# Projection and routing products of the attention units as four products 32 columns wide

## The chip, the cores and the metric

The kernel runs on one core of a Trainium2 chip. The metric is the time of one execution on the device, in microseconds. Every run stated here is of the same program on the same inputs.

## What is computed

A block of a transformer over 2048 tokens of 256 features: cross-attention with 16 heads of 16 features onto 1601 context rows, then a mixture of 8 experts in which each expert picks its 128 best tokens. Cut to what matters:

```python
x = x + xcond(layernorm(x), ctx, ctx, tau, delta, Wq, bq, Wk, bk, Wv, bv, Wo, bo)
x = x + ffn(layernorm(x), Wg, W1, b1, W2, b2)

def xcond(query, key, value, tau, delta, ...):
    q, k, v = heads(query @ Wq.T + bq), heads(key @ Wk.T + bk), heads(value @ Wv.T + bv)
    scores = (einsum('bhqd,bhkd->bhqk', q, k) * tau + delta) / sqrt(DK)
    x = einsum('bhqk,bhkd->bhqd', softmax(scores), v)
    return merged(x) @ Wo.T + bo                      # the projection

def ffn(x, Wg, W1, b1, W2, b2):
    logits = einsum('bsh,eh->bse', x, Wg)             # the routing
    G, I = top_k(swapaxes(softmax(logits), 1, 2), 128)
    out = gelu(x[I] @ W1 + b1) @ W2 + b2
    return zeros_like(x).at[I].add(G * out)
```

All inputs are float32.

## The kernel before, in words

The 2048 queries are cut into 4 blocks of 512 (`NB`, 4 tiles of 128 each) and the 16 heads into 4 groups of 4 (`G`, `HG`). One *unit* is one block and one group: 13 tiles of 128 keys, and for each of them four score products (one a head), four exponentials on ScalarE, and one product with the values. The scores of a unit are shifted by the row maxima, which come from an earlier pass over the same keys and queries: 32 products of maxima (`p1`, the first nine of them called `early`) are woven into the unit before, and VectorE reduces each.

TensorE's work in a unit is issued in an order written out by hand (`ORDER_PLAIN`, `ORDER_POST` and others): digits are scores, `P` is a product with the values, `u` takes the next *use* from a plan. A use writes one of two PSUM buffers `W`, in turn; VectorE reads it and frees it. So use n may start only once VectorE is done with use n - 2 (`ring`, the wait on `w_free`). VectorE goes through the uses in the same order.

The first unit of each block but the first also carries the tail of the block before (`POST`), as eight uses, two of each kind, a piece of two query tiles each: `turn` (transposes of the attention's output), `proj` (its product with `Wo`, which VectorE adds to the residual, line 1524, before it takes the statistics of the second layernorm), `xnT` (transposes of the normalised rows) and `route` (the product with `Wg`, of which VectorE takes the maximum and the difference, lines 1547 and 1549). `proj` and `route` are both written by `from_turned`: per tile two products (the two halves of the 256 features) that add up in PSUM, with the turned rows as stationary operand (128 columns) and the 256 columns of `Wo`, or the 8 of `Wg`, as moving operand. The order around them in a unit with the tail, from the plan: `... P u(p1) u(proj 0) 1 u(p1) 2 3 u(p1) ...`, `... 3 u(proj 1) 0 u(p1) ...`, `... u(early 1) u(route 0) 0 u(early 2) ...`, `u(early 4) u(route 1) 0 u(mT) ...`; `mT` turns the maxima into rows.

The last block's tail doesn't go this way: it has functions of its own (`project_tile`, line 1294, `route_tile`, line 1301), after the last unit.

Scores, maxima and value products are 32 columns wide: a product whose result has 128 rows is issued as four, one for each 32 columns of the stationary operand (`in_columns`, line 1126), and the value products of the four heads of a group go to the four places, too (`product_v`, line 1220). Scores and maxima are bfloat16, the value products, projection and routing are float32. Every product in the program is a weight load and a product in the trace; a float32 one leaves two records of each.

Of the kernel before, what the change touches and what calls it, by code (L numbers as in the profile page):

```python
# [21 lines left out]
P = 128  # L22
S, SK, D, H = 2048, 1601, 256, 16
DK = D // H
NC = D // P
# [8 lines left out]
HSLOT = P // HG  # L34
# [199 lines left out]
def build(nc, x, ctxT, wqT, wkT, wvT, woT, wgT, bq, bk, bv, bo, tau, fside, w1, b1, w2, b2, out):  # L234
    with ExitStack() as ctx:
        def sb(name, shape, dt=F32):
            return ctx.enter_context(nc.sbuf_tensor(name, shape, dt))
# [19 lines left out]
        turned = sb("turned", [P, NC, QB])  # L257
# [761 lines left out]
        def _(pe):  # L1019
# [100 lines left out]
                return W[(parity + k) % 2]  # L1120


            def in_columns(place, weights, moving):

                for lo in range(0, P, HSLOT):
                    ins = pe.matmul(place[lo:lo + HSLOT, :], weights[:, lo:lo + HSLOT], moving, start=True, stop=True)  # L1126
                return ins

            def maxima(b, g, k, w, columns=True):

                hh, t, half = k // (TB * 2), k // 2 % TB, k % 2
                lo, n = HALF[half]
                if k == 0 and isinstance(b, int) and (b, g) == (0, 0):
                    pe.wait_ge(q_first, 16 * NPROD)
                elif k == 0:
                    pe.wait_ge(q_loaded[g], affine(b, 16 * NPROD, 0 if g == 0 else 16 * NPROD))
                    if b == 0:
                        pe.wait_ge(k_loaded[g], 16 * NPROD)
                for c in range(2):
                    queries = q_st[0:R_MAX, g, hh, t * P:(t + 1) * P]  # L1140
                    keys = k_st[0:R_MAX, g * HG + hh, lo + c * n:lo + (c + 1) * n]
                    if columns:
                        ins = in_columns(w[:, c, 0:n], queries, keys)
                    else:
                        ins = pe.matmul(w[:, c, 0:n], queries, keys, start=True, stop=True)  # L1145
                ins.then_inc(w_ready, 1)
# [21 lines left out]
            def from_turned(weights, cols, first, n, w):  # L1168

                for t in range(n):  # L1170
                    for c in range(NC):
                        ins = pe.matmul(w[:, 0, t * cols:(t + 1) * cols], turned[:, c, (first + t) * P:(first + t + 1) * P],  # L1172
                                        weights[:, c, :], start=c == 0, stop=c == NC - 1)
                ins.then_inc(w_ready, 1)


# [2 lines left out]
            def ring_use(kind, k, b, g, base, parity, n, order):  # L1179

                if kind == "turn":
                    pe.wait_ge(w_free, base + order.index(("aT", 0)) + 1)
                elif kind in NEEDS:
                    pe.wait_ge(w_free, base + order.index((NEEDS[kind], k)) + 1)
                w = ring(base, parity, n)
                if kind == "p1":
                    maxima(*following(b, g), k, w)
                elif kind == "early":
                    maxima(*following(*following(b, g)), k, w)
                elif kind == "mT":  # L1190
                    turn_max(*following(b, g), w)
                elif kind == "aT":
                    turn_attn(*before(b, g), w)
                elif kind == "turn":
                    turn_rows(attn, *piece_tiles(b - 1, k), w)
                elif kind == "proj":
                    from_turned(wo_sb, D, *piece_tiles(b - 1, k), w)
                elif kind == "xnT":
                    pe.wait_ge(xn2_ready, piece_count(b - 1, k))
                    turn_rows(xn, *piece_tiles(b - 1, k), w)  # L1200
                else:
                    from_turned(wg_sb, E, *piece_tiles(b - 1, k), w)

            def scores(b, g, s, hh, first):
                n = s * HG + hh
                if n == 0:
                    pe.wait_ge(m_loaded, unit(b, g, 16, 16))
                read = last_user(n, ST_PLACE)
                if read >= 0 or not first:
                    pe.wait_ge(exp_done, unit(b, g, QK_UNIT, read + 1))  # L1210
                in_columns(st[:, ST_PLACE[n], :], k_st[0:R_ALL, g * HG + hh, s * P:(s + 1) * P], q_st[0:R_ALL, g, hh, :]) \
                    .then_inc(st_ready, 1)
# [63 lines left out]
            for t in range(TB):  # L1276
                ins = pe.transpose(aT_ps[:, t * P:(t + 1) * P], pv_sb[:, t * P:(t + 1) * P], ident[:, :])  # L1277
# [43 lines left out]
            with pe.Fori(0, BITS // DIGIT) as i:  # L1321
                for t in range(NT):
                    if t in REACHED_FROM:
                        pe.wait_ge(reached_ready, affine(i, len(REACHED_FROM), REACHED_FROM.index(t) + 1))
                    ins = pe.matmul(W[0][:, 0, 0:LEVELS * E], ones_bf[:, :], reached[:, :, t, :],  # L1325
                                    start=t == 0, stop=t == NT - 1)
# [6 lines left out]
            for t in range(NT - 1):  # L1333
                pe.matmul(rank[:, :, t + 1:NT, :], ones_bf[:, :],
                          mask[:, :, t, :].unsqueeze(2).broadcast_to([P, 2, NT - 1 - t, E]),
                          start=False, stop=t == NT - 2)
            pe.matmul(W[1][:, 0, 0:NT * E], ones_bf[:, :], mask[:, 0, :, :].rearrange("p t e -> p (t e)"),
                      start=True, stop=True).then_inc(rank_ready, 1)
# [487 lines left out]
```

## Time and profile before

| | |
|---|---|
| three runs | 793.88, 796.33, 796.87 us; median 796.33 |
| the profiled execution | 796.34 us, its span 794.6 us |
| TensorE products (PE) | 757.5 us busy, 95% of the span |
| TensorE weight loads (PEld) | 391.2 us, 49% |
| VectorE (DVE) | 614.1 us, 77% |
| ScalarE (ACT) | 513.9 us, 65% |
| GpSimd (POOL) | 93.7 us, 12% |
| mean granted TensorE clock | 0.987 of full |

The span runs from the first to the last instruction; the profiled execution's own time has 1.7 us more around it. Busy time of TensorE counts products from their start to a modelled end, and products overlap, so that the distance from one start to the next is a better measure of what a product holds the engine for than its length. Times in the rows are microseconds from the span's start.

### The profile page before, as it was taken

To read this page: it belongs to the slowest core of one execution; us is meant where nothing else is said; L and a number is where in the kernel's file an instruction comes from. 1 tells how busy PE (TensorE), PEld (TensorE's weight loads), DVE (VectorE), ACT (ScalarE), POOL (GpSimd) and SP (SyncE) were. 2 spreads that over 40 slices of the span, in tenths; PEclk is the share of its full clock that TensorE was granted. 3 is DMA by queue.
4 is the path that set the end of the run, shared out by engine and by line. 5 is a ranking of instruction groups with operands and counts; after the bars stand their busy time and mean duration, and the time that the engine had idled before them with its cause. 6 is when DMAs were issued, how large, how long until landed. Compare 5 with 4: busy or idle time off the path is not lost.

```text
span 794.6 us, 23592 instructions
## 1 busy us (share of the span) xinstructions
PE 757.5 (95%) x10293; PEld 391.2 (49%) x10293; DVE 614.1 (77%) x903; ACT 513.9 (65%) x987; POOL 93.7 (12%) x109
## 2 busy tenths in 40 slices
PE   7789999999999999999999999999999989888996
PEld 5444344444444544444454444444544423777995
DVE  4597998889998898989888988898888800776440
ACT  3463677777777778787677777776678797201321
POOL 4366400000001000000000000001000000202452
PEclk9899999999999999999999999999999999999999
DMA  8445815000001000000010000000000002970121
GB/s 280 118 116 134 200 47 189 20 5 23 3 22 55 22 3 22 2 22 7 18 54 23 2 22 22 2 22 28 30 2 3 2 2 77 380 285 21 34 35 20
DMA packets 33917, 47.17 MB, mean 59 GB/s; under 512 B 4153, under 2 KB 28434, under 8 KB 33402
## 3 DMA queue, kind: packets, MB, share of 16 engines
q1 hardware_dynamic: 30234, 40.51, 16.5%
q0 software_dynamic: 1728, 2.38, 1.8%
q10 hardware_dynamic: 1856, 2.82, 1.1%
q8 instruction: 79, 1.29, 0.7%
q14 instruction: 20, 0.16, 0.1%
HBM read 33.58 MB, written 9.93 MB: 55 GB/s over the span
## 4 chain that ended last, share of the span: by engine, by line
PE 85%; DVE 6%; ACT 3%; issue 2%; DMA 2%; ACTq 1%; POOL 1%; DVEq 0%; POOLq 0%
PE psum L1126 43%; PE psum L1220 22%; PE psum L1367 4%; PE psum L1382 3%; DVE mx L1491 2%; PE psum L1172 2%; ACT p_ring L945 2%; PE psum L1050 2%; PE psum L1145 1%; DMA x_res<-in_x 1%; PE psum L1159 1%; PE psum L1165 1%; PE psum L1067 1%; DVE p_ring L1707 1%; PE psum L1325 1%
## 5 line engine op out<-in xcount | busy, mean ns | idle before, releaser
L945 ACT ACTIVATE p_ring<-psum 128x512 f32<-128x512 f32 x832 | 442.0, 602 | 140.8 <-PE psum L1126 138.5
L1491 DVE TENSOR_REDUCE mx<-psum 128x1 f32<-128x802 f32 (+1 forms) x512 | 486.1, 987 | 52.2 <-PE psum L1126 36.0
L1126 PE MATMUL psum<-q_st,k_st 101*32 101x512 bf16 x3328 | 276.5, 381 | 5.7 <-ACT p_ring L945 5.2
L1126 PE MATMUL psum<-k_st,q_st 99*32 99x401 bf16 (+1 forms) x3824 | 247.7, 335 | 1.5 <-DVE mx L1491 0.8
L1220 PE MATMUL psum<-p_ring,v_sb 128*32 128x512 f32 x1664 | 216.5, 593 | 0.0
L1126 PEld LDWEIGHTS psum<-k_st,q_st 99*32 99x32 bf16 x3824 | 94.1, 96 | 147.8 <-DVE mx L1491 57.3
L1126 PEld LDWEIGHTS psum<-q_st,k_st 101*32 101x32 bf16 x3328 | 88.6, 96 | 144.6 <-ACT p_ring L945 102.8
L1010 ACT ACTIVATE hT<-psum,b_sb 128x128 f32<-128x128 f32 x64 | 17.5, 380 | 81.4 <-PE psum L1367 81.4
L1220 PEld LDWEIGHTS psum<-p_ring,v_sb 128*32 128x32 f32 x1664 | 50.0, 110 | 26.1 <-ACT pv_sb L928 3.2
L759 POOL TENSOR_TENSOR ve<-mv,eps_sb 128x2 f32<-128x2 f32 x6 | 1.2, 194 | 456.9 <-DVE mv L1540 456.9
L1033 PE MATMUL psum<-ident 128*128 128x128 f32 x236 | 33.8, 298 | 2.4 <-POOL ident L657 1.9
L1033 PEld LDWEIGHTS psum<-ident 128*128 128x128 f32 x236 | 30.7, 208 | 3.4 <-POOL ident L657 1.9
L1145 PE MATMUL psum<-k_st,q_st 99*128 99x401 bf16 (+1 forms) x68 | 17.8, 354 | 7.4 <-issue 5.3
L812 POOL DMA_INDIRECT out_x<-pv_sb,token x8 | 19.8, 2474 | 27.5 <-DVE pv_sb L1769 27.5
L1769 DVE SCALAR_TENSOR_TENSOR pv_sb<-psum,gate,v_sb 128x256 f32<-128x256 f32 x8 | 3.9, 484 | 23.9 <-PE psum L1382 23.9
L1514 DVE RECIPROCAL rden<-psum 128x16 f32<-128x16 f32 x15 | 3.9, 257 | 17.7 <-PE psum L1159 17.7
L767 POOL TENSOR_TENSOR rstd<-ve,half_pow 128x1 f32<-128x1 f32 x4 | 2.2, 546 | 126.4 <-DVE ve L1654 126.4
L1635 DVE RECIPROCAL rden<-psum 128x16 f32<-128x16 f32 x1 | 0.3, 258 | 21.8 <-PE psum L1277 21.8
L1050 PE MATMUL psum<-wslot,turned 128*128 128x512 f32 x32 | 16.3, 594 | 0.3 <-issue 0.3
L874 ACT ACTIVATE p_ring<-p_ring 128x1024 bf16<-128x1024 f32 (+2 forms) x9 | 7.9, 888 | 13.3 <-POOL p_ring L677 11.2
L1145 PEld LDWEIGHTS psum<-k_st,q_st 99*128 99x128 bf16 x68 | 5.5, 101 | 21.5 <-DVE mx L1491 10.6
L798 POOL DMA_INDIRECT x_res<-xn_rows,token x8 | 10.0, 1252 | 42.7 <-DVE token L1747 42.7
(175 smaller groups left out, 543.3 us busy)
## 6 DMA issues: line engine op xcount, KB each, us to landing
k_st<-in_w SPq DMA_DIRECT2D x6, 1024.0 KB, 11.5
q_st<-qparts SPq DMA_DIRECT2D x84, 64.0 KB, 2.3
wslot<-in_w SPq DMA_DIRECT2D x4, 1024.0 KB, 10.3
k_st<-kparts SPq DMA_DIRECT2D x18, 208.0 KB, 4.5
qparts<-p_ring SPq DMA_DIRECT2D x6, 384.0 KB, 4.1
out_x<-x_res SPq DMA_DIRECT2D x4, 512.0 KB, 3.0
xn_rows<-xn SPq DMA_DIRECT2D x4, 512.0 KB, 3.3
q_st<-in_w SPq DMA_DIRECT2D x2, 1024.0 KB, 14.4
```

Source lines behind the costliest of these rows:

```text
L812: pool.indirect_dma_start(out=out[:, :], out_offset=bass.IndirectOffsetOnAxis(ap=token[:, e:e + 1], axis=0), in_=y_sb[e % 2], in_offset=No ...
L945: act.activation(p_ring[:, p_place(g, s), hh, :], st[:, ST_PLACE[n], :], ACT.Exp).then_inc(exp_done, 1)
L1010: ins = act.activation(hT[:, e % 2, f, :], W[e % 2][:, f // 4, (f % 4) * P:(f % 4 + 1) * P], ACT.Gelu_apprx_tanh, bias=b1_sb[:, e, f:f + 1])
L1033: pe.matmul(place[:, 0:P], ident[:, :], ident[:, :], start=True, stop=True)
L1050: ins = pe.matmul(w[:, k, 0:take], weights[:, c, m * P:(m + 1) * P], rows[:, c, lo + k * QB:lo + k * QB + take], start=c == 0, stop=c == N ...
L1126: ins = pe.matmul(place[lo:lo + HSLOT, :], weights[:, lo:lo + HSLOT], moving, start=True, stop=True)
L1145: ins = pe.matmul(w[:, c, 0:n], queries, keys, start=True, stop=True)
L1172: ins = pe.matmul(w[:, 0, t * cols:(t + 1) * cols], turned[:, c, (first + t) * P:(first + t + 1) * P], weights[:, c, :], start=c == 0, sto ...
L1220: ins = pe.matmul(pv[hh * HSLOT:(hh + 1) * HSLOT, :], v_sb[:, s, g * HG + hh, :], p_ring[:, p_place(g, s), hh, :], start=s == 0, stop=s == ...
L1367: ins = pe.matmul(W[e % 2][:, f // 4, (f % 4) * P:(f % 4 + 1) * P], w1_sb[e][:, c, f * P:(f + 1) * P], exT[e % 2][:, c, :], start=c == 0, ...
L1382: ins = pe.matmul(y_ps[e % 2], hT[:, e % 2, f, :], w2_sb[e][:, f, :], start=f == 0, stop=f == NF - 1)
L1491: dve.tensor_reduce(mx[:, t * HG + hh, half:half + 1], w[:, :, 0:HALF[half][1]], AX.XY, ALU.max) \
```

## The change

`in_columns` takes the `start` and `stop` flags of an accumulation as arguments, with the former values as default, and `from_turned` calls it in place of a product 128 columns wide:

```diff
-            def in_columns(place, weights, moving):
+            def in_columns(place, weights, moving, start=True, stop=True):
 
                 for lo in range(0, P, HSLOT):
-                    ins = pe.matmul(place[lo:lo + HSLOT, :], weights[:, lo:lo + HSLOT], moving, start=True, stop=True)
+                    ins = pe.matmul(place[lo:lo + HSLOT, :], weights[:, lo:lo + HSLOT], moving, start=start, stop=stop)
                 return ins
...
             def from_turned(weights, cols, first, n, w):
                 for t in range(n):
                     for c in range(NC):
-                        ins = pe.matmul(w[:, 0, t * cols:(t + 1) * cols], turned[:, c, (first + t) * P:(first + t + 1) * P],
-                                        weights[:, c, :], start=c == 0, stop=c == NC - 1)
+                        ins = in_columns(w[:, 0, t * cols:(t + 1) * cols], turned[:, c, (first + t) * P:(first + t + 1) * P],
+                                         weights[:, c, :], start=c == 0, stop=c == NC - 1)
                 ins.then_inc(w_ready, 1)
```

The semaphore that tells VectorE of the result is raised by the last of the products, as before. Transposes, the turned maxima and the tail of the last block stay as they are.

## Rows read from the trace of the kernel before

**Rows 1.** The page: busy time by engine, and the chain that ended last.
```profile
PE 757.5 (95%) x10293; PEld 391.2 (49%) x10293; DVE 614.1 (77%) x903; ACT 513.9 (65%) x987; POOL 93.7 (12%) x109
...
PE 85%; DVE 6%; ACT 3%; issue 2%; DMA 2%; ACTq 1%; POOL 1%; DVEq 0%; POOLq 0%
```

**Rows 2.** Windows (length; busy, (instructions) of PE, PEld, DVE, ACT, POOL): plain units, tail unit.
```profile
190.00:230.00 40.00, 39.98 (x658) 16.80 (x648) 36.36 (x44) 30.95 (x59) 0.00 (x0) 1.00 0.07 21
230.00:268.00 38.00, 37.50 (x513) 19.57 (x509) 31.80 (x51) 25.74 (x50) 2.58 (x8) 1.00 0.09 31
```

**Rows 3.** Grouped lines of TensorE: the changed line, and the token lists' products.
```profile
L1172 PE MATMUL psum<-wo_sb,turned 128*128 128x256 f32 x48 | 11.9, 390 | 0.0
...
L1172 PE MATMUL psum<-wg_sb,turned 128*128 128x8 f32 x48 | 6.3, 257 | 0.0
...
L1347 PE MATMUL psum<-p_ring,turned 128*128 128x5 bf16 x64 | 2.2, 166 | 0.0
```

**Rows 4.** Timeline (start, length, engine, line, what) around both projection pieces of one block.
```profile
237.61 0.99 DVE L1491 TENSOR_REDUCE mx<-psum 128x1 f32<-128x800 f32 x1 [0.21 <-PE psum L1126]
...
238.71 1.59 PEld L1172 LDWEIGHTS psum<-wo_sb,turned 128*128 128x128 f32 x8 [0.36 <-DVE mx L1491]
...
240.64 0.40 PE L1126 MATMUL psum<-q_st,k_st 101*32 101x512 bf16 x4
...
240.75 0.69 DVE L1524 TENSOR_TENSOR x_res<-psum,x_res 128x512 f32<-128x512 f32 x1 [0.94 <-PE psum L1172]
...
242.21 1.03 PE L1220 MATMUL psum<-p_ring,v_sb 128*32 128x512 f32 x8
...
243.00 0.98 DVE L1491 TENSOR_REDUCE mx<-psum 128x1 f32<-128x802 f32 x1
243.07 0.39 PE L1126 MATMUL psum<-q_st,k_st 101*32 101x512 bf16 x4
...
244.17 1.99 PE L1172 MATMUL psum<-wo_sb,turned 128*128 128x256 f32 x8
...
246.09 0.40 PE L1126 MATMUL psum<-q_st,k_st 101*32 101x512 bf16 x4
```

**Rows 5.** Windows: two stretches behind the projection pieces, columns as in rows 2.
```profile
240.75:245.01 4.26, 4.26 (x64) 2.18 (x60) 4.26 (x8) 3.64 (x7) 0.72 (x2) 1.00 0.00 0
246.54:250.80 4.26, 4.00 (x68) 1.57 (x60) 4.26 (x9) 4.19 (x8) 0.98 (x3) 1.00 0.36 123
```

**Rows 6.** Timeline: VectorE's maxima before the transposes of that unit.
```profile
252.86 2.79 DVE L1491 TENSOR_REDUCE mx<-psum 128x1 f32<-128x800 f32 x3 [0.21 <-PE psum L1126]
```

**Rows 7.** Timeline around the first routing piece, then behind the second one.
```profile
258.79 0.97 PEld L1172 LDWEIGHTS psum<-wg_sb,turned 128*128 128x128 f32 x8 [0.37 <-DVE mx L1491]
...
258.89 0.99 DVE L1491 TENSOR_REDUCE mx<-psum 128x1 f32<-128x800 f32 x1 [0.21 <-PE psum L1126]
...
259.78 0.40 PE L1126 MATMUL psum<-q_st,k_st 101*32 101x512 bf16 x4
...
259.93 0.18 PEld L1126 LDWEIGHTS psum<-k_st,q_st 99*32 99x32 bf16 x8
260.01 0.52 PE L1126 MATMUL psum<-k_st,q_st 99*32 99x401 bf16 x8
...
260.35 0.60 PE L1126 MATMUL psum<-q_st,k_st 101*32 101x512 bf16 x8
...
262.78 0.99 DVE L1491 TENSOR_REDUCE mx<-psum 128x1 f32<-128x802 f32 x1 [0.31 <-PE psum L1126]
...
263.82 0.20 PEld L1152 LDWEIGHTS psum<-ident_bf,m_parts 128*8 128x8 bf16 x3
263.87 0.28 PE L1152 MATMUL psum<-ident_bf,m_parts 128*8 128x128 bf16 x2
```

**Rows 8.** Timeline: the last value product, which had waited: loads, and its second set.
```profile
670.41 0.16 PEld L1220 LDWEIGHTS psum<-p_ring,v_sb 128*32 128x32 f32 x8 [0.75 <-ACT p_ring L945]
...
670.87 0.61 PE L1220 MATMUL psum<-p_ring,v_sb 128*32 128x512 f32 x4
```

## The prediction

> **What bounds the kernel now.** I read the page first: TensorE is busy 95% of the span, and 85% of the chain that ended last is TensorE's, VectorE 6%, ScalarE 3% [rows 1]. Time that TensorE saves in the attention units can therefore reach the end, as long as no other engine sets the place where it is saved. Then I read the windows. An ordinary attention unit leaves VectorE about a tenth and ScalarE over a fifth of its time idle while TensorE has none; in a unit that also carries the tail of the query block before, TensorE idles 0.5 us in 38, and that is the only kind of unit in which the changed line runs [rows 2]. The grouped lines give its size: 48 records for the projection, 48 for the routing, 11.9 and 6.3 us busy [rows 3]. A float32 product leaves two records, so 48 is 3 blocks x 2 pieces x 2 tiles x 2 chunks x 2 records: six projection pieces and six routing pieces in the run, eight records each, with the last block not among them. So 18 us is all that the edit touches. What decides is the timeline around one piece of each kind: what it costs from its neighbours' view, and which engine releases what stands behind it.
>
> **The change, part by part.** Each product 128 columns wide becomes four that are 32 wide, at the four column places. Per piece 8 records of product and 8 of load become 32 and 32; over twelve pieces that adds 576 TensorE instructions. No wait, no DMA, no buffer and no order changes; the semaphore is still raised by the last product.
>
> Projection, today. The loads of the first piece start at 238.71 and the next score product starts at 240.64: 1.93 us. In the second piece the product starts at 244.17 and the next score at 246.09: 1.92 us [rows 4]. What streaming alone would take is shown by the kernel's own 32-wide float32 products, those of the values: four side by side, two records each, 512 columns, hold TensorE from 242.21 to 243.07 [rows 4]. That is 0.43 us per set of four records, so 0.215 us for 256 columns, and 8 sets take 1.72 us. The missing 0.20 us of each piece is what a change of width costs: the load that nothing covers, and the gap before the first 32-wide score.
>
> Projection, after. The 32-wide form has an uncovered first load too. Where a value product had to wait, its load started at 670.41 and its second set at 670.87: 0.46 us against the usual 0.43, so 0.03 us [rows 8]. The first piece then runs 238.71 + 0.03 + 1.72 = 240.46, where the next score starts at 240.64 today: 0.18 us won on TensorE. Its start can't move: VectorE's maximum, begun at 237.61 and 0.99 long, frees the buffer at 238.60, and the 0.11 us to the load is the release [rows 4]. VectorE wins less: the last set starts at 238.74 + 7 x 0.215 = 240.25, such a product ends 0.38 to 0.39 us later [rows 3], so the residual sum starts about 240.67 where it starts at 240.75 [rows 4], 0.08 us earlier. VectorE is then busy without a break until 245.01 [rows 5], so this 0.08 is what the second piece inherits: the maximum that frees its buffer ends at 243.98 [rows 4], in future at 243.90. With 0.11 us of release, 0.03 of load and 1.72 of streaming the next score starts at 245.76 in place of 246.09: **0.33 us** for both pieces together, since the second piece also loses the 0.08 us by which its start lies behind that release today.
>
> Does the 0.33 last? ScalarE begins its next exponentials when that score arrives and is busy 4.19 of the next 4.26 us [rows 5], so it moves as a whole; VectorE's run of maxima at 252.86 has waited for TensorE just before [rows 6] and moves too. DMAs, loads of queries and the vector chain hang on the same signals and shift along. I count all 0.33.
>
> Routing, today: load at 258.79, next score at 259.78, 0.99 us [rows 7]. The products are 8 columns wide, so it is a row of loads, not of streams. After, I have two ends. If the four places load at once, each set costs one exposed 32-wide load, 0.03 us [rows 8]: 8 x 0.03 = 0.25 us. If the short products are passed on one by one as fast as in the scores, where 8 take from 260.01 to 260.35, 0.042 us each [rows 7], it is 32 x 0.042 = 1.34 us. The nearest row is that of the token lists, also 5 columns on a load of its own: 64 products in four runs are busy 2.2 us [rows 3], 0.55 us a run of 16, of which 0.166 is the last product's own length, so 0.026 us each: 32 x 0.026 = 0.82 us. I take 0.82 + 0.03, 0.14 us less than now, and the choice hardly matters, because what follows doesn't hang on TensorE. The first score behind the routing is followed by a product for maxima that needs the buffer of the maximum that VectorE began at 258.89; that ends at 259.88 whatever the routing does. Its loads start at 259.93 and it streams at 260.01 [rows 7]. Freed of the score before it, it could stream at about 259.95: **0.06 us** won, not 0.14 or 0.74. The second routing piece is the same picture: the maximum begun at 262.78 ends at 263.77, the row of maxima loads at 263.82 and streams at 263.87 [rows 7]; **0.03 us** at most. The logits gain nothing either, being next on VectorE only after these maxima. The chain of waits hides this, since TensorE's score and VectorE's release end within hundredths of each other and the chain names TensorE. What is late next is thus VectorE's release, and TensorE idles there.
>
> **Sum.** (0.33 + 0.06 + 0.03) x 3 blocks = 1.26 us. The profiled execution took 796.34 us (span 794.6), the median of the runs is 796.33, so both give **795.1 us**, 0.16% faster. A difference under 0.5%, here 4 us, can't be told from no change.
>
> **Rivals.**
> (a) The cost of changing width stays: 32-wide loads of float32 delay every set by the 0.03 us of [rows 8] instead of the first alone, 7 x 0.03 = 0.21 us per piece: 0.33 + 0.09 - 0.42 leaves nothing. For it: no row shows four float32 sets of 256 columns in a row. Against: in the value product the second set's load is covered, 0.86 us for two sets [rows 4]. Time 796.3.
> (b) The routing's gain gets through: VectorE's release is no wall, because earlier scores let the rest of the unit close up. Then each of six pieces gives 0.99 - 0.25 = 0.74 us, 4.4 in all, with 1.0 of the projection: 5.4, so 790.9. For it: the chain names TensorE without a break there, and ScalarE idles. Against: the two releases in [rows 7].
> (c) Slower: the passing on of short products binds in the routing piece. It decides from 0.031 us per product (0.99 / 32) and both engines pay, since the logits come late as well. At 0.042 us the next score starts at 258.79 + 0.03 + 1.34 = 260.16 instead of 259.78, so 0.37 us lost per piece: (2 x 0.37 - 0.33) x 3 = 1.2 us, 797.6. For it: four times the instructions for the same work. Against: 0.026 us per list product [rows 3].
> (d) Slower still: TensorE's sequencer is itself what paces the unit. In an ordinary unit 658 products pass in 40 us, 0.061 us each [rows 2], and I have read that as streaming; were it the sequencer's limit, a piece of either kind would take 32 x 0.061 = 1.95 us and the load. The first projection piece would end at 240.69 (0.05 lost), the second 0.03 later than today, each routing piece 0.99 later: 2.06 x 3 = 6.2 us, 802.5. For it: the average of every ordinary unit lies near that figure. Against: 0.042 us in the run of scores and 0.026 in the lists [rows 3, 7], and that the streams of an ordinary unit fill its time by themselves. The Trainium skill states the rule behind it ("TensorE: Matmul & The Clock Gate", section "Wait — 56ns, not 53.3ns?"): with hardware decode off, the sequencer spends about 62 ns on every matmul, which binds once the array's work per matmul is shorter. By that rule 32 x 0.062 = 1.98 us would be an estimate of a piece; the short runs of this trace that go faster don't agree with it.
>
> **How the numbers follow.** Forecast 0.60, (a) 0.16, (b) 0.09, (c) 0.10, (d) 0.05. The forecast's own range is 794.3 to 795.7. The three runs lie 3 us apart, so 792.0 to 798.0 holds the forecast, (a), (c) and that spread, and leaves out (b) and (d). Faster by over 0.5% (below 792.3) is most of (b): 0.08. Slower by over 0.5% (above 800.3) is (d) and a little of (c) that comes out dearer: 0.06. Within: 0.86.
>
> **What would show it.** The changed line with 192 product records of each kind, 32 columns wide; a projection piece 1.75 us from first load to next score; the scores behind it starting with no gap; a routing piece under 0.99 us; behind each routing piece some tenths of TensorE idle that end on VectorE's maximum; units with the tail 0.4 us shorter and all others unchanged. I am wrong if the routing piece takes longer than now, if those units shorten by a microsecond or more, or if another kind of unit changes.

## The result and the profile after

The changed kernel takes 793.84 us (median of 22 runs, 791.76 to 795.49), the kernel before 796.0 us (median of 22 runs beside them, 793.04 to 797.2). The ratio is 0.9978, with a 95% interval of 0.9968 to 0.9987: 1.0 to 2.5 us faster, which is under the 0.5% that counts as a difference here. (The ratio is that of the means and stands for 1.8 us; the medians differ by 2.2.) The forecast was 795.1 us and no change that can be told: the time lies within the 792.0 to 798.0 us given for that, but 0.5 us under the forecast's own range, 794.3 to 795.7. The profiled execution took 792.38 us, its span 790.7 us.

The page after, busy time by engine and the chain that ended last:

```profile
PE 751.4 (95%) x10581; PEld 383.2 (48%) x10581; DVE 612.9 (78%) x903; ACT 514.4 (65%) x987; POOL 93.8 (12%) x109
...
PE 83%; DVE 7%; ACT 3%; DMA 3%; issue 3%; ACTq 1%; POOL 1%; DVEq 0%; POOLq 0%
```

Against [rows 1], TensorE has 288 more products and 288 more loads, together the 576 instructions worked out in the prediction, and is 6.1 us less busy. The span is only 3.9 us shorter. VectorE's and ScalarE's busy times are the same within 1.2 us. So TensorE gained time that didn't reach the end, and the question is where it went.

The lines of the changed products (engine, operation, count: shortest, median and longest in ns, first and last start, forms):

```profile
L1126 PEld LDWEIGHTS psum<-wo_sb,turned x192: 106/110/110, 237.0 to 545.3; 128*32 128x32 f32 x192
L1126 PE MATMUL psum<-wo_sb,turned x192: 376/379/403, 237.1 to 545.5; 128*32 128x256 f32 x192
L1126 PE MATMUL psum<-wg_sb,turned x192: 169/176/197, 256.8 to 562.4; 128*32 128x8 f32 x192
```

In place of 48 records of each kind [rows 3] there are 192, 32 columns wide, and they are recorded under line 1126 now, the line of the helper.

**One unit with a tail.** I measure a unit from the start of one copy of the value sums to the start of the next (line 928, one in each unit). The windows of the first such unit, columns as in [rows 2], of the kernel before:

```profile
230.06:274.16 44.10, 43.60 (x616) 22.54 (x612) 37.04 (x58) 30.41 (x59) 2.58 (x8) 1.00 0.10 33
```

and of the changed kernel:

```profile
228.38:272.04 43.66, 42.18 (x711) 20.67 (x708) 36.67 (x58) 30.57 (x59) 2.59 (x8) 1.00 0.11 35
```

TensorE's busy time falls by 1.42 us, the unit by 0.44 us. The other 0.98 us is idle time: 0.50 us before, 1.48 us after. The three units with a tail measure 44.11 us each before, and 43.67, 43.66 and 43.68 after; the ordinary ones keep their 35.43 to 35.45 and 36.23 to 36.25 us in both kernels. So the units give 1.32 us in all.

**The projection pieces.** The timeline of the changed kernel around both (start, length, engine, line, what, idle time before and what ended it):

```profile
237.03 1.48 PEld L1126 LDWEIGHTS psum<-wo_sb,turned 128*32 128x32 f32 x32 [0.36 <-DVE mx L1491]
...
238.79 0.43 PE L1126 MATMUL psum<-q_st,k_st 101*32 101x512 bf16 x4
...
239.06 0.69 DVE L1524 TENSOR_TENSOR x_res<-psum,x_res 128x512 f32<-128x512 f32 x1 [0.93 <-PE psum L1126]
...
242.31 1.48 PEld L1126 LDWEIGHTS psum<-wo_sb,turned 128*32 128x32 f32 x32 [0.39 <-DVE mx L1491]
...
244.07 0.43 PE L1126 MATMUL psum<-q_st,k_st 101*32 101x512 bf16 x4
```

From first load to next score a piece holds TensorE for 238.79 - 237.03 = 1.76 us, and 244.07 - 242.31 = 1.76 us the second time, against 1.93 and 1.92 us in [rows 4]. VectorE's release sets the start of the piece before and after; only the second piece of the kernel before starts 0.08 us later than that, as the prediction read it, and in the changed kernel it no longer does.

**The routing pieces.** The same view around both of them:

```profile
256.78 0.34 PEld L1126 LDWEIGHTS psum<-wg_sb,turned 128*32 128x32 f32 x29 [0.36 <-DVE mx L1491]
...
256.88 0.99 DVE L1491 TENSOR_REDUCE mx<-psum 128x1 f32<-128x800 f32 x1 [0.21 <-PE psum L1126]
...
257.05 0.38 PE L1126 MATMUL psum<-q_st,k_st 101*32 101x512 bf16 x1
257.06 0.19 PE L1126 MATMUL psum<-wg_sb,turned 128*32 128x8 f32 x3
...
257.92 0.53 PE L1126 MATMUL psum<-k_st,q_st 99*32 99x401 bf16 x8 [0.45 <-DVE mx L1491]
...
260.70 0.99 DVE L1491 TENSOR_REDUCE mx<-psum 128x1 f32<-128x802 f32 x1 [0.31 <-PE psum L1126]
...
261.75 0.28 PE L1152 MATMUL psum<-ident_bf,m_parts 128*8 128x128 bf16 x2 [0.54 <-DVE mx L1491]
261.81 0.17 DVE L1549 TENSOR_TENSOR lg<-psum,lg_max 128x16 f32<-128x16 f32 x1
261.81 0.10 PEld L1126 LDWEIGHTS psum<-q_st,k_st 101*32 101x32 bf16 x3
261.81 0.40 PE L1126 MATMUL psum<-q_st,k_st 101*32 101x512 bf16 x3
261.86 0.28 PE L1152 MATMUL psum<-ident_bf,m_parts 128*8 128x128 bf16 x2
```

The first score behind the piece starts 257.05 - 256.78 = 0.27 us after the piece's first load, where it was 0.99 us [rows 7]. That score is the quarter of one place; the last three products of the piece start just behind it in the other places. But the next product for maxima has to wait for the maximum that runs from 256.88 to 257.87, so TensorE stands idle for 0.45 us; behind the second piece it is 0.54 us. Those two waits, 0.99 us together, are the idle time that the change added to the window.

**What lies outside these units.** The medians differ by 2.2 us and the units give 1.32. In the two profiled executions the rest is at the ends of the run. The copies of the value sums before:

```profile
L928 ACT ACTIVATE pv_sb<-psum x16: 592/592/597, 123.0 to 671.5; 128x512 f32<-128x512 f32 x16
```

and after:

```profile
L928 ACT ACTIVATE pv_sb<-psum x16: 589/591/598, 121.3 to 668.6; 128x512 f32<-128x512 f32 x16
```

The first comes 1.7 us earlier, although no changed instruction has run by then (the first starts at 237.0 us). The windows show a difference of clock there (the number behind POOL is the granted TensorE clock, of full speed), before:

```profile
70.00:80.00 10.00, 7.78 (x42) 4.94 (x40) 5.10 (x12) 3.58 (x5) 8.55 (x8) 0.83 0.48 114
...
720.00:732.00 12.00, 9.84 (x95) 9.44 (x94) 6.17 (x15) 1.33 (x6) 3.41 (x3) 0.86 0.07 22
```

and after:

```profile
70.00:80.00 10.00, 7.57 (x62) 4.20 (x61) 6.79 (x14) 4.96 (x8) 8.55 (x8) 1.00 0.49 118
...
720.00:732.00 12.00, 10.00 (x119) 9.59 (x120) 7.60 (x17) 2.82 (x11) 1.90 (x2) 1.00 0.12 34
```

Before, part of each stretch ran at the lower level, 1.2 GHz, and after, all of it at 2.4 GHz. That doesn't belong to one kernel: with the same instructions up to that point, the stretch to the first copy took anything from 121.4 to 124.2 us in the runs below. One run that has the changed products (the routing twice) shows 123.1 us and 0.83 in the first stretch, like the kernel before, and the kernel before has timed runs at a mean clock of 0.993, as high as any of the changed one. A straight line of time against mean granted clock, with one slope and an offset for each kernel, through 70 timed runs (29 of the kernel before, 34 of the changed one and 7 of a third one below) gives 0.35 us for a thousandth of the clock, and at equal clock the changed kernel lies 1.4 us under the one before (95%: 1.0 to 1.8). The 1.32 us of the units lies within that. The remainder goes with the clock, whose mean was 0.9898 in the changed kernel's runs and 0.9878 in those of the kernel before, which by that line is 0.7 us; why it differs is open.

### The profile page after: what moved, and what is told of

Read it like the earlier page. It is cut to its first block, busy times and chain, and to the rows that moved or that the text cites. A ratio compares the mean times of both kernels' runs of the same rounds, so it can differ in the third digit from the quotient of the medians.

```text
span 790.7 us, 24168 instructions
## 1 busy us (share of the span) xinstructions
PE 751.4 (95%) x10581; PEld 383.2 (48%) x10581; DVE 612.9 (78%) x903; ACT 514.4 (65%) x987; POOL 93.8 (12%) x109
## 4 chain that ended last, share of the span: by engine, by line
PE 83%; DVE 7%; ACT 3%; DMA 3%; issue 3%; ACTq 1%; POOL 1%; DVEq 0%; POOLq 0%
PE psum L1126 45%; PE psum L1220 22%; PE psum L1382 3%; PE psum L1367 3%; DVE mx L1491 3%; ACT p_ring L945 2%; PE psum L1050 2%; PE psum L1145 1%; DMA x_res<-in_x 1%; PE psum L1159 1%; DMA x_res<-xn_rows,token 1%; PE psum L1165 1%; DVE p_ring L1707 1%; PE psum L1325 1%; PE psum L1067 1%
```

## The experiments

One theory stood behind all of them, the prediction's: the projection gains what the change of width cost it, and the routing gains next to nothing, because VectorE's release of a buffer is what the next product waits for. The rival was that the two aren't separate, or that the routing's shorter piece reaches the end in another place. As single runs scatter by 4 us, most verdicts rest on the length of the units with a tail, which repeats within 0.03 us.

| kernel | three units with a tail, us | time, us (runs) |
|---|---|---|
| before | 44.11, 44.11, 44.11 | 796.0 (22) |
| changed | 43.67, 43.66, 43.68 | 793.84 (22) |
| projection alone | 43.78, 43.77, 43.77 | 792.01 (1) |
| routing alone | 43.99, 44.00, 43.99 | 794.56 (1) |
| changed, one score ahead | 43.45, 43.44, 43.45 | 794.61 (1) |
| changed, score and values ahead | 43.19, 43.19, 43.19 | 791.49 (7) |
| before, the same order | 44.53, 44.53, 44.52 | 797.72 (1) |
| two products 64 wide | 43.93, 43.92, 43.93 | 795.65 (1) |
| changed, routing twice | 43.66, 43.67, 43.69 | 793.43 (1) |
| changed again | 43.67, 43.67, 43.67 | 793.74 (12) |

### Each half alone

The projection alone is 32 wide, the routing 128 wide as before:

```diff
-                        ins = in_columns(w[:, 0, t * cols:(t + 1) * cols], turned[:, c, (first + t) * P:(first + t + 1) * P],
-                                         weights[:, c, :], start=c == 0, stop=c == NC - 1)
+                        put = in_columns if cols == D else pe.matmul
+                        ins = put(w[:, 0, t * cols:(t + 1) * cols], turned[:, c, (first + t) * P:(first + t + 1) * P],
+                                  weights[:, c, :], start=c == 0, stop=c == NC - 1)
```

> Projection 32 wide, routing left 128 wide. The distance between two copies of the value sums marks a unit with tail: 44.11 us before, 43.67 with the whole change. Theory (the projection gives 0.33 us a unit, the routing about 0.1, because VectorE's release stands behind it): 43.78 us, so three quarters of the whole change. Rival (the gain is that of the routing pieces, which fell from 0.99 to 0.28 us): near 44.1.

The other half has the routing alone 32 wide:

```diff
-                        put = in_columns if cols == D else pe.matmul
+                        put = in_columns if cols == E else pe.matmul
```

> Routing 32 wide, projection left 128 wide. Theory: units with tail of 44.00 us, 0.11 under before, although each routing piece is 0.7 us shorter; TensorE then idles about half a microsecond behind each piece, ended by VectorE's maximum. Rival (the routing carries the gain): about 43.7 us or less.

Measured: 43.78, 43.77 and 43.77 us with the projection alone, 43.99 to 44.00 us with the routing alone. The projection gives 0.33 to 0.34 us of a unit and the routing 0.11 to 0.12 us, together the 0.44 us of the whole change: the parts add up. The windows of the unit tell the same from TensorE's side. Projection alone:

```profile
228.54:272.32 43.78, 43.28 (x664) 22.50 (x660) 36.85 (x58) 30.42 (x59) 2.58 (x8) 1.00 0.10 34
```

Routing alone:

```profile
228.79:272.78 43.99, 42.51 (x664) 20.70 (x660) 36.87 (x58) 30.56 (x59) 2.58 (x8) 1.00 0.10 33
```

With the projection alone, TensorE's idle time is 0.50 us, as before the change; with the routing alone it is 1.48 us, as after. The routing is the whole source of the idle time: it takes 1.09 us from TensorE's busy time and shortens the unit by about a tenth of that.

### Filling the idle time: one score ahead

If TensorE idles behind the routing pieces because the next use isn't released, work that needs no release can stand ahead of that use. In the order of the units with a tail (step 10 of 13) the next score goes ahead of the product for maxima that waits behind the first routing piece:

```diff
-              "0u12u3 0uPu1uPu23u 01u23uPuu 0u12uP3uu 0u12u3Pu 01uPu23").split()
+              "0u12u3 0uPu1uPu23u 01u23uPuu 01u2uP3uu 0u12u3Pu 01uPu23").split()
```

> The changed kernel with one score product moved ahead of the maxima product that waits for VectorE behind the first routing piece (key tile 10: 0 u 1 2 u P 3 u u becomes 0 1 u 2 u P 3 u u). Theory (TensorE idles there only for lack of work in its order): 0.21 us of score fits into the idle 0.45 us, units with tail of 43.3 to 43.5 us. Rival (VectorE's own work paces this stretch, whatever TensorE does): 43.67 us as now.

Measured: 43.45, 43.44, 43.45 us, 0.22 us less than the changed kernel. The window of the first unit, and from its timeline the product for maxima behind the score that was put ahead:

```profile
229.90:273.35 43.45, 42.29 (x712) 20.55 (x708) 36.68 (x58) 30.57 (x60) 2.58 (x8) 1.00 0.11 34
```

```profile
259.45 0.53 PE L1126 MATMUL psum<-k_st,q_st 99*32 99x401 bf16 x8 [0.23 <-DVE mx L1491]
```

The wait has shrunk from 0.45 to 0.23 us. The idle time is recoverable, and by an order alone.

### Filling both places

Besides the score, a product with the values (`P`) goes ahead of the turned maxima behind the second routing piece:

```diff
-              "0u12u3 0uPu1uPu23u 01u23uPuu 0u12uP3uu 0u12u3Pu 01uPu23").split()
+              "0u12u3 0uPu1uPu23u 01u23uPuu 01u2uP3uu 0Pu12u3u 01uPu23").split()
```

> As the one before, and behind the second routing piece the value product of the key tile (0.86 us) moved ahead of the turned maxima (0 u 1 2 u 3 P u becomes 0 P u 1 2 u 3 u). Theory: 0.45 to 0.55 us of idle time filled behind the second piece, at the price of the turned maxima about 0.1 to 0.3 later; units with tail of 42.9 to 43.3 us, the run 1.2 to 2.3 us under the changed kernel, 791.5 to 792.6 us if that is 793.84. Rival (VectorE paces the stretch): 43.67 us and no gain; second rival (the turned maxima come too late for the next unit, whose scores need them): 43.7 us or more, with the loss at the start of the next unit.

Measured: 43.19 us in all three units, 0.48 us less than the changed kernel and 0.92 us less than the one before. The time is 791.49 us (median of 7 runs, 790.44 to 793.8) beside 795.99 us of the kernel before; the ratio is 0.9958 (0.9942 to 0.9973). At equal clock, by the line above, it lies 2.8 us under the kernel before (2.2 to 3.5), and 3 x 0.92 is 2.76. This is the fastest version in the table. The window of its first unit:

```profile
228.69:271.88 43.19, 42.29 (x712) 19.90 (x708) 36.55 (x58) 30.46 (x59) 2.58 (x8) 1.00 0.11 35
```

Its timeline around both places:

```profile
258.23 0.53 PE L1126 MATMUL psum<-k_st,q_st 99*32 99x401 bf16 x8 [0.23 <-DVE mx L1491]
...
260.80 0.99 DVE L1491 TENSOR_REDUCE mx<-psum 128x1 f32<-128x802 f32 x1
...
261.31 1.07 PE L1220 MATMUL psum<-p_ring,v_sb 128*32 128x512 f32 x8
...
261.84 0.08 PEld L1152 LDWEIGHTS psum<-ident_bf,m_parts 128*8 128x8 bf16 x1 [0.37 <-DVE mx L1491]
...
262.17 0.27 PE L1152 MATMUL psum<-ident_bf,m_parts 128*8 128x128 bf16 x2
...
262.60 0.68 DVE L1509 CAST m_rows<-psum 8x512 bf16<-8x512 f32 x1 [0.51 <-PE psum L1152]
```

The wait behind the first piece is 0.23 us, as with the score alone. Behind the second, the value product fills the wait, and its price can be read as well: the turned maxima are released and loaded at 261.84 us but start at 262.17, when the value product is through, and VectorE waits 0.51 us for them. The price is smaller than what is won; that VectorE has slack in the unit (36.55 us busy of 43.19) is the likely reason, but no run isolates it.

### The same order in the kernel before

Is that gain one of the order, or one that the change made possible? The last order, with the 128-wide products:

> The kernel before (both products 128 wide) with the order of the run with score and value product ahead. Theory: TensorE has no idle time behind a wide routing piece, so there is nothing to fill, and the turned maxima only come later: units with tail of 44.0 to 44.3 us against 44.11. Rival (the order is better by itself, whatever the width): 43.6 us, 0.5 under before.

The diff is the one above, put on the kernel before. Measured: 44.53, 44.53 and 44.52 us. The expectation of 44.0 to 44.3 us missed by 0.22 us: the loss was to be 0.2 us at most and is 0.42 us. The timeline behind the second routing piece:

```profile
264.04 0.99 DVE L1491 TENSOR_REDUCE mx<-psum 128x1 f32<-128x802 f32 x1
...
265.05 0.40 PE L1126 MATMUL psum<-q_st,k_st 101*32 101x512 bf16 x4
...
265.28 1.03 PE L1220 MATMUL psum<-p_ring,v_sb 128*32 128x512 f32 x8
...
266.14 0.27 PE L1152 MATMUL psum<-ident_bf,m_parts 128*8 128x128 bf16 x2
...
266.56 0.68 DVE L1509 CAST m_rows<-psum 8x512 bf16<-8x512 f32 x1 [1.02 <-PE psum L1152]
```

With the wide routing the score behind it starts at 265.05 us, just as VectorE's maximum ends (264.04 + 0.99 = 265.03), so there is no idle time for the value product to go into, and all of it delays the turned maxima: they start 266.14 - 264.04 = 2.10 us after the maximum before them began, against 263.87 - 262.78 = 1.09 us in [rows 7], and VectorE waits 1.02 us. The score ahead of the first place has a price too: the second routing piece starts 32.74 us into the unit, against 32.60 in the kernel before, so up to 0.14 of the 0.42 us can come from there. The same edit of the order is worth -0.48 us a unit in the changed kernel and +0.42 us in the one before: the room that the change made in the routing is what the order uses.

### Half the width

Two products 64 wide in place of four:

```diff
-                        ins = in_columns(w[:, 0, t * cols:(t + 1) * cols], turned[:, c, (first + t) * P:(first + t + 1) * P],
-                                         weights[:, c, :], start=c == 0, stop=c == NC - 1)
+                        for lo in range(0, P, 64):
+                            ins = pe.matmul(w[lo:lo + 64, 0, t * cols:(t + 1) * cols],
+                                            turned[:, c, (first + t) * P + lo:(first + t) * P + lo + 64],
+                                            weights[:, c, :], start=c == 0, stop=c == NC - 1)
```

> Projection and routing as two products 64 wide, side by side. The question is what the 0.2 us of a wide piece are: the uncovered load, or the change of width itself. Theory (any change of width between neighbours costs the same gap on the way in and out, and only the load is halved): a projection piece of 1.85 to 1.90 us from first load to next score, a routing piece of 0.55 to 0.75 us, units of 43.85 to 43.95 us. Rival (only products over all 128 columns wait for the array; two places are as good as four): a projection piece of 1.76 to 1.80 us, units of 43.65 to 43.75 us.

Measured: 43.93, 43.92, 43.93 us. The timeline of the second projection piece and the first routing piece:

```profile
243.87 1.49 PEld L1173 LDWEIGHTS psum<-wo_sb,turned 128*64 128x64 f32 x16 [0.42 <-DVE mx L1493]
...
245.43 0.39 PE L1173 MATMUL psum<-wo_sb,turned 128*64 128x256 f32 x2
245.75 0.40 PE L1126 MATMUL psum<-q_st,k_st 101*32 101x512 bf16 x4
...
258.45 0.58 PEld L1173 LDWEIGHTS psum<-wg_sb,turned 128*64 128x64 f32 x16 [0.37 <-DVE mx L1493]
...
259.05 0.40 PE L1126 MATMUL psum<-q_st,k_st 101*32 101x512 bf16 x4
```

This projection piece holds TensorE for 1.88 us, 0.12 us more than at 32 columns and 0.04 us less than at 128, with the same streaming; the first one takes 1.91 us, a little over the expected range. The last products of the second piece (in narrow windows of the timeline, so that they stand apart from the others) show where the cost lies. The kernel before:

```profile
245.78 0.38 PE L1172 MATMUL psum<-wo_sb,turned 128*128 128x256 f32 x1
```

The changed kernel:

```profile
243.85 0.43 PE L1126 MATMUL psum<-wo_sb,turned 128*32 128x256 f32 x4
```

On the way out, the next score starts 0.31 us behind the last product at 128 columns (246.09 in [rows 4]), 0.32 us behind the last pair at 64, and 0.22 us behind the last set at 32 (244.07 above), which is the time of streaming alone. On the way in, the second set starts 0.29 to 0.32 us behind the first at 128 columns, 0.24 to 0.27 at 64 and 0.22 to 0.24 at 32, by the starts in the traces; all sets between are 0.21 to 0.22 us apart at every width. So most of what the change won in the projection is that the width is now the same as in the scores around it, and not that it is smaller: half the width keeps the whole cost on the way out. The Trainium skill states it as a rule ("TensorEngine Tiling (Array Packing)", section "Key Properties"): changing the tiling mode, and not just the tile, drains TensorE. The trace agrees, and puts 0.12 to 0.15 us on a piece that changes mode in and out at 64 columns.

### The routing twice

Whether the routing's length counts at all is tested by doubling it:

```diff
-                for t in range(n):
-                    for c in range(NC):
-                        ins = in_columns(
+                for _ in range(2 if cols == E else 1):
+                    for t in range(n):
+                        for c in range(NC):
+                            ins = in_columns(
```

> The changed kernel with all products of a routing piece issued twice, the second time over the first: 64 in place of 32, some 0.25 to 0.3 us more per piece. Theory (VectorE's release ends later than TensorE's work there, by half a microsecond): units with tail stay within 0.05 us of 43.67, and the idle time behind the pieces shrinks by as much as they grow. Rival (TensorE paces the stretch, as the chain of waits of the kernel before says): 44.2 us.

Measured: 43.66, 43.67, 43.69 us, the changed kernel's own. The timeline around the first routing piece:

```profile
258.58 0.63 PEld L1126 LDWEIGHTS psum<-wg_sb,turned 128*32 128x32 f32 x63 [0.37 <-DVE mx L1492]
...
259.13 0.38 PE L1126 MATMUL psum<-q_st,k_st 101*32 101x512 bf16 x1
...
259.73 0.53 PE L1126 MATMUL psum<-k_st,q_st 99*32 99x401 bf16 x8 [0.17 <-DVE mx L1492]
```

The piece holds TensorE for 0.55 us, twice the 0.27 us, and the idle time behind it falls from 0.45 to 0.17 us by the same 0.28 us. The product for maxima starts where VectorE lets it. So the 0.72 us that TensorE gains in each routing piece is shown to be absorbed by that wait, save for 0.11 us in the unit.

### The changed kernel again

> The changed kernel once more, for its time beside the kernel before on this chip, and for a second trace. All theories: units with tail of 43.67 us. The body from the first to the last copy of the value sums lies 1.2 us under before; if the parts ahead of it and behind it, which the change doesn't touch, differ from before by as much again in both directions, then what the time won beyond 1.3 us is their spread; if they are again 1 us or more shorter than before, something outside the units is faster too.

Measured: 793.74 us (median of 12 runs, 791.64 to 795.14) beside 796.32 us of the kernel before (17 runs, 793.79 to 797.65); the ratio is 0.9969 (0.9958 to 0.998), and the three units measure 43.67 us. The ratio lies within the interval of the first set of runs. The body, from the first to the last copy of the value sums, is 1.3 us shorter than before, the part ahead of it 1.6 us and the part behind it 0.3 us. So the part ahead was over 1 us shorter a second time and the part behind was not, and the expectation's question isn't decided by these two traces. The 123.1 us of the run before this one speaks for spread.

## Why the prediction was right, and where it wasn't

- **The projection, 0.33 us a unit.** The half alone measured 0.33 to 0.34. Inside it the terms were a little off: a piece takes 1.76 us where 1.75 stood, the first piece gave TensorE 0.17 us by its length where 0.18 stood, and the residual sum on VectorE, which was to start 0.08 us earlier, starts only about 0.01 us earlier in the unit, as the last place starts its last product 0.05 us behind the first place. The maximum behind it starts 0.10 us earlier all the same. What the second piece inherits is thus about what was worked out, though not by the record that was named for it; why the two records differ is open.
- **That it lasts.** Behind the second piece TensorE and ScalarE run about 0.33 us earlier in the unit, and TensorE does so up to the routing.
- **The routing piece, 0.82 us after.** This step failed: 0.27 us. The term was mis-sized by three, because I took its nearest row from the token lists [rows 3], whose products are bfloat16 and fill the whole array, one behind the other. Here four places load at once: the 32 products, each with its load, start within 0.26 us, 8.5 ns from one to the next, or 34 ns in each place. That is near my lower end of 0.25 us [rows 8]. The Trainium skill states the rule ("TensorEngine Tiling (Array Packing)", section "Key Properties"): different tiles can load and multiply in parallel. The trace agrees. The miss didn't cost the forecast, as the length of the piece doesn't bind, which the prediction had said ahead and the routing twice shows.
- **The routing's gain, 0.06 + 0.03 us.** Measured 0.08 and 0.04 us by the rows: the product behind the first piece streams 0.13 us behind VectorE's maximum before and 0.05 us after, the one behind the second piece 0.10 and 0.06 us. The unit shows 0.11 us. That VectorE's release takes over was the point on which the forecast stood, and it is shown by the idle times behind the pieces and by the doubled routing.
- **The sum.** 0.44 us a unit and 1.32 us in the run, where 0.42 and 1.26 stood. The medians show more, 2.2 and 2.6 us; what the units don't give goes with the granted clock at the ends of the run. The forecast had no term for that. Of the 1.3 us by which 793.84 lies under the forecast, 0.8 are this part and 0.3 come from the kernel before, whose median over 22 runs is 796.0 and not 796.33. So the time lies under the forecast's own range, and only the wider one, with the scatter of the three runs in it, holds it.
- **The rivals.** (a) no gain: refuted by the projection alone. (b) the routing's gain gets through: refuted, units 0.44 us shorter and not the 1.8 of that case. (c) and (d) need at least 0.031 us for each short product; they took 0.0085. The Trainium skill's 62 ns for each product, named beside (d) ("TensorE: Matmul & The Clock Gate", section "Wait — 56ns, not 53.3ns?"), therefore doesn't bind in this program.
- **What the prediction didn't ask.** It named the idle tenths behind each routing piece, and stopped there. It didn't see that they could be filled by an order, for another 0.48 us a unit. And the expectation for that order in the kernel before missed by 0.22 us or more: it priced the late turned maxima too low and left out the score ahead in the first place.

Not settled: why the clock was granted a little more often to the changed kernel, and whether that lasts in other sets of runs.

## What to carry to other kernels

A product that stands alone among narrower ones pays for the change of width on both sides, so give it the width of its neighbours; a saving from this is small, here 0.17 us for each piece, and it reaches the end only where the next product isn't waiting for another engine. Where it is waiting, look for independent work to put ahead of the wait, but after the change and not before: the same order that won 0.48 us a unit once the routing was short lost 0.42 us while it was long. Where a part is small against the scatter of whole runs, measure the stretch in which it runs, by two copies of the same instruction in the trace.

## What was unexpected of the hardware

The four places work independently even between unlike products. In the timeline after, a score starts in one place at 257.05 us while the routing's last products still start in the others at 257.06. Turned maxima (8 columns wide, line 1152) start at 261.75 and 261.86 us with scores started at 261.81 between them, and neither waits for the other: products of 8 columns in one place don't hold up those of 32 beside them, while a piece 64 wide does delay the scores behind it (1.88 against 1.76 us). And 32 float32 products with only 8 columns of moving data, 32 wide, hold TensorE for 0.27 us with their loads, under half of what sixteen products 64 wide need (0.60 us).
